# Reordering the end of the attention loop and the start of the expert stage

### What is the reference?

```python
h = concatenate([tokenizer(x), txt], axis=1)                 # 64 x 82 x 256
# attention, 16 heads of 16
xn = layernorm(layernorm(h)); q, k, v = split(xn @ w_qkv + b_qkv)
attn = softmax(q @ k.T * scale + relative_bias)              # per sequence and head, 82 x 82
h = h + (attn @ v) @ w_out + b_out
# experts on the first 2048 tokens' rows, 2 of 8 experts for each token
g = gelu(layernorm(h)[tok] @ w1_A[e].T @ w1_B[e])            # 256 -> 64 -> 1024
y[tok] += weight * (g @ w2_A[e].T @ w2_B[e])                 # 1024 -> 64 -> 256
h = h + y
```

### What does the change do?

The diff touches the order of instructions on three engines, and the order in which psQ's banks are given out. On VectorE, in the last four steps, `normalise(b - 2)` stands between the two halves of `shift`, and behind the loop `own_wb(0)` stands ahead of `normalise(NB - 2)` and `own_wa(0)` behind it. On TensorE, `low(0)` comes behind `turn(NB - 1, 2)`, `weigh(NB - 1)` ahead of `hidden(0)`, and `turn_back(NB - 1)` ahead of `low(1)`. On ScalarE the copies follow that order. No instruction is added or taken away.

```diff
@@ uses
-        uses += earlier[1:2] + [("project", n) for n in projected(b)] + ([("low", 0)] if b == NB else []) + earlier[2:3]
+        uses += earlier[1:2] + [("project", n) for n in projected(b)] + earlier[2:3] + ([("low", 0)] if b == NB else [])
@@ TensorE
             turn_back(NB - 2)
+            turn(NB - 1, 2)
             low(0)
-            turn(NB - 1, 2)
             turn(NB - 1, 3)
             turn_att(NB - 2)
+            weigh(NB - 1)
             hidden(0)
-            weigh(NB - 1)
+            turn_back(NB - 1)
             low(1)
-            turn_back(NB - 1)
             project(NTL - 2)
@@ ScalarE
             copy_probT(NB - 1, 1)
-            copy_t1(0)
             copy_probT(NB - 1, 2)
             copy_probT(NB - 1, 3)
             copy_attT(NB - 2)
+            copy_t1(0)
+            copy_oT(NB - 1)
             gelu(0, 0)
-            copy_oT(NB - 1)
             gelu(0, 1)
@@ VectorE
                 shift(b, 0)
+                if b >= NB - 4:
+                    normalise(b - 2)
                 shift(b, 1)
-                if b >= 2:
+                if 2 <= b < NB - 4:
                     normalise(b - 2)
...
+            own_wb(0, owners[0])
+            normalise(NB - 2)
             own_wa(0, owners[0])
             owners[1] = experts(1)
-            normalise(NB - 2)
-            own_wb(0, owners[0])
             own_wa(1, owners[1])
             normalise(NB - 1)
```

### What does the profiler show before the change?

The page is one execution under the profiler, slowest core; times in us unless marked ns, Lnnn a source line. Parts: engine busy times, 40 slices in busy tenths (PEclk is TensorE's granted clock), DMA queues, the critical chain, the costliest instruction groups (busy, mean ns, idle before and its releaser), DMA issues.

```text
span 624.8 us, 21214 instructions
## 1 busy us (share of the span) xinstructions
PE 582.1 (93%) x8306; PEld 494.5 (79%) x8306; DVE 493.8 (79%) x1023; ACT 386.0 (62%) x867; POOL 318.1 (51%) x407
## 2 busy tenths in 40 slices
PE   9999989899999999999999999999999799999940
PEld 8788868678887878888888888888887678889830
DVE  2665868899898988999998899888887656766517
ACT  1222134267667667777777676776667767777724
POOL 1520520649978577787844335664233367744430
PEclk9999999999999999999999999999999999999985
DMA  8990004111101116114343232212362346754439
GB/s 308 389 344 0 2 9 131 52 45 33 36 28 56 34 47 214 44 56 124 101 138 95 86 94 66 76 54 81 74 107 61 87 105 157 142 125 112 85 122 324
DMA packets 56846, 66.34 MB, mean 106 GB/s; under 512 B 27372, under 2 KB 43116, under 8 KB 56236
## 3 DMA queue, kind: packets, MB, share of 16 engines
q1 hardware_dynamic: 51948, 54.71, 29.8%
q0 software_dynamic: 4800, 10.27, 6.4%
HBM read 36.18 MB, written 18.00 MB: 87 GB/s over the span
## 4 chain that ended last, share of the span: by engine, by line
PE 66%; DVE 7%; issue 4%; DMA 2%; ACT 2%; SPq 0%; POOL 0%; POOLq 0%; DVEq 0%
PE psQ L1359 11%; PE psQ L1327 10%; PE psO L1369 7%; PE psS L1479 7%; PE psS L1350 6%; PE psO L1494 5%; PE psQ L1393 5%; PE psQ L1337 5%; PE psO L1377 4%; DVE mx L1777 2%; PE psQ L1464 2%; DMA prob<-entry_rows 2%; PE psO L1384 1%; PE psQ L1507 1%; DVE qk_space L1765 1%
## 5 line engine op out<-in xcount | busy, mean ns | idle before, releaser
L1619 ACT ACTIVATE probT<-psQ 82x328 f32<-82x328 f32 x256 | 110.1, 438 | 20.7 <-PE psQ L1359 18.3
L1777 DVE TENSOR_REDUCE mx<-psS 82x8 f32<-82x656 f32 x128 | 106.1, 829 | 12.0 <-PE psS L1350 11.6
L1359 PE MATMUL psQ<-ident_all,prob 82*82 82x82 f32 x1024 | 113.5, 236 | 1.3 <-DVE qk_space L1765 0.8
L1359 PEld LDWEIGHTS psQ<-ident_all,prob 82*82 82x82 f32 x1024 | 89.6, 120 | 29.0 <-issue 7.6
L1779 DVE TENSOR_TENSOR prob<-psS,mx 82x656 f32<-82x656 f32 x128 | 107.1, 837 | 4.4
L1611 ACT ACTIVATE prob<-prob 82x656 f32<-82x656 f32 x128 | 94.9, 742 | 4.7 <-DVE prob L1779 3.9
L1198 POOL TENSOR_TENSOR big<-big,po 128x256 f32<-128x256 f32 x41 | 29.9, 730 | 105.3 <-ACT po L1606 104.9
L1327 PE MATMUL psQ<-hT,wqkv 128*128 128x328 f32 (+10 forms) x320 | 80.5, 385 | 0.0
L1815 DVE COPY qk_space<-ex_weights 64x640 f32 x78 | 42.3, 542 | 27.0 <-PE psQ L1507 23.8
L1589 ACT ACTIVATE oT<-psO 128x328 f32<-128x328 f32 x64 | 28.4, 444 | 54.8 <-PE psO L1369 54.8
L1267 POOL DMA_INDIRECT entry_rows<-yv,slot_entry x39 | 39.3, 1007 | 34.8 <-ACT yv L1664 26.6
(11 more groups left out here) (279 smaller groups left out, 1154.4 us busy)
## 6 DMA issues: line engine op xcount, KB each, us to landing
fused_rows<-in_txt SPq DMA_DIRECT2D x1, 4928.0 KB, 18.2
vv<-vs SPq DMA_DIRECT2D x24, 164.0 KB
big<-in_patches SPq DMA_DIRECT2D x2, 1600.0 KB, 11.0
out<-big SPq DMA_DIRECT2D x25, 128.0 KB, 3.8
big<-entry_rows SPq DMA_DIRECT2D x6, 512.0 KB, 6.6
ex_weights<-in_wa SPq DMA_DIRECT2D x8, 320.0 KB, 3.8
ex_weights<-in_wb SPq DMA_DIRECT2D x8, 320.0 KB, 4.9
normed_rows<-yv SPq DMA_DIRECT2D x16, 128.0 KB, 4.3
```

Source lines behind the costliest of these rows:

```text
L1359: mm = te.transpose(bank(("turn", 4 * b + g))[0:T, s * T:s * T + T], prob[:, b % 2, g, s, :], ident_all[0:T, 0:T])
L1619: act.activation(probT[:, b % 2, g, :, :].rearrange("p s t -> p (s t)"), bank(("turn", 4 * b + g))[0:T, 0:4 * T], ACT.Copy).then_inc(S["pr ...
L1777: v.tensor_reduce(mx[:, half, :, :], s4, X, ALU.max).then_inc(S["max_ready"], 1)
```

### How long did it take before?

| | |
|---|---|
| time, median of 3 | 628.04 us (626.61 to 629.08) |
| the profiled execution | 626.78 us, span 624.8 us |
| PE (TensorE matmul) busy | 582.1 us, 93% |
| DVE (VectorE) busy | 493.8 us, 79% |
| ACT (ScalarE) busy | 386.0 us, 62% |
| step 63's scores start | 487.28 us |
| weighted sums of sequence 62 start | 493.03 us |
| first `hidden` starts, after a PE gap of 1.33 us | 498.55 us |
| first `down` starts | 505.12 us |
| PE busy in 490 to 495 and in 495 to 500 | 3.28 us and 3.52 us of 5 |
| granted TensorE clock in 470 to 515 | 1.00 |

### What was predicted before the run?

No engine is full where the change acts; a loop of waits through VectorE, ScalarE and TensorE sets the time. Loop 3.9 + 0.3 = 4.2 us lost, less a little slack, gives 632.0 us, range 628.0 to 634.2.

### Faster or slower?

Change in run time: +1.6%.

The changed kernel took 636.25 us (median of 10 runs, 635.03 to 641.68) against 627.7 us before (10 runs, 626.55 to 629.46). The ratio is 1.0155, with a 95% interval of 1.0122 to 1.0187: slower by 1.6%, clear of the noise. The forecast was 632.0 us, 628.0 to 634.2. The profiled execution took 636.06 us, its span is 633.2 us.

The account below looks back on a forecast made before the run.

Parts of the forecast that it names:

- The last four steps of the loop lose 3.9 us by their waits: Last four attention-loop sequences: division between the score halves adds 0.5 + 1.4 + 0.6 + 0.6, and 0.8 us: 3.9 us.
- one circle of exponential, weighted sums, transposes back, division and second half: Last four sequences: period 1.41 + 1.99 + 0.70 + 1.65, about 5.75 us instead of 5.2; about 6.6 with value projection.
- The hand-over to the expert stage is even, 0.5 us at most: Hand-over: earlier up-projection weights remove most of one wait, the first down-side product waits anew: even, +0.5 us at most.
- a wait of 1.33 us on TensorE: Hand-over: the wait ahead of the up-projection, mostly removed because its expert weights come earlier.
- a new one of 1.3 us: Hand-over: first down-side product behind a division and 0.88 us copy, holding TensorE's last transpose and weighted sums: 1.3 us.
- A little slack taken off: Whole kernel: the full-TensorE expert stage keeps the earlier loss, 4.2 us, less a little for slack.
- The way to a faster kernel: Loop and hand-over: division costs no wait, TensorE saves 0.5 us per sequence, hand-over gives back 1.33 us: 625.5 us.
- that coincidence: Attention loop: transposes back finish about when the first half is shifted, as read in 488 to 490.

### Why was the prediction wrong?

The change made the kernel 8.6 us slower between the medians (636.25 against 627.7 us), from two causes. About 4 us are waits: the division in the middle of the last four softmax steps lengthens the circle through VectorE, ScalarE and TensorE (23.97 us for these steps instead of 19.98). Most of the rest is TensorE's clock, which fell to 0.50 for about 10 us in the profiled execution, behind the idle gaps that the new order opens. With these gaps filled by transposes that nobody reads and the order of the real work unchanged, the clock stayed at 1.00 in the profiled execution, and the kernel took 632.13 us, 4.2 above the kernel before measured beside it (627.9).

- **The last four steps of the loop lose 3.9 us by their waits: right.** The forecast had one circle of exponential, weighted sums, transposes back, division and second half, 5.75 us a step and about 6.6 with the value projection. The trace of the changed kernel has 5.78 and 6.63, and 3.99 us in all; one after the other the steps lost 0.63, 1.44, 0.59 and 1.33 us, where the forecast added up 0.5, 1.4, 0.6 and 1.4. With only the division moved, the kernel took 631.96 us against 628.18. With ScalarE's copies ahead of its second exponential, the sums of the step with the value projection no longer waited, and the next scores started 0.54 us earlier: that part of the circle is shown too.
- **The hand-over to the expert stage is even, 0.5 us at most: right for its waits, wrong for its time.** This is the step that failed. In the changed kernel it took 15.61 us against 12.09, so 3.52 us. With the clock held at 1.00 it took 12.26 us, 0.17 more than before. The forecast added up the new order with durations read where the granted clock was 1.00, and did not ask whether the clock would stay there. The first `hidden` alone, the up-projection's 32 matmuls, took 3.13 us instead of 2.06.
- **The clock was left out.** The forecast gave a wait of 1.33 us on TensorE back and put a new one of 1.3 us in its place, and priced both as lost time only. The new order of the hand-over alone, with a gap of 1.52 us where the clock fell, took 632.01 us against 628.18; filling that gap and the next one brought it to 629.1 us, against 627.9. With only the division moved and the hand-over in its old order, the clock fell as well in the traced execution, and the hand-over took 14.51 us instead of 12.09. The Trainium skill, page "TensorE: Matmul & The Clock Gate", section "A second HAM failure mode: psum-queue depth-cycling", tells of a kernel in which frequent short idles between groups of matmuls made the clock swing between its two levels. The traces agree, with 1.00 and 0.50 as the levels and gaps of up to 2.6 us between the groups.
- **A little slack taken off: wrong.** Nothing was absorbed. The expert stage kept its shift of 7.5 us to its end, and another 0.7 us came in the last transfers, where one wait of 1.02 us is new. Its cause is open: the same wait is 1.01 us with the hand-over alone and 0.29 with the division alone, and with all gaps filled there are two, of 0.85 and 0.39.
- **The way to a faster kernel**, a division that costs no wait because the transposes back end with the first half, did not come about: the division waited 0.71 to 1.40 us in each of the four steps. The forecast had read that coincidence from a step in which the sums started right behind the scores, and the later exponential takes just this away.

What stays open: which gap brings the clock down. In the changed kernel it fell behind the last gap, of 2.24 us; with that gap filled it fell behind one of 1.35 us, which had done nothing before; and with the hand-over alone and its gaps filled it fell behind gaps of 0.73 and 0.49 us that the kernel before has too. With only the division moved, four of five executions kept a mean clock like the kernel before (0.979 to 0.980), while in the fifth the clock fell three times in the last steps and the hand-over and once at 55 us, and it took 638.75 us. Of the ten runs of the changed kernel six lie between 635.03 and 636.33 us and four between 639.26 and 641.68, these at mean clocks of 0.959 to 0.965 where the profiled one has 0.974, so that they seem to have lost the clock more than once; no trace of these was taken. The kernel before may lose it at times as well: in its largest set, of 15 executions, the mean clocks go from 0.983 down to 0.974 and the spans from 624.1 up to 627.9 us, and only one execution, with 0.985, was traced. It was not tried with its own gaps filled.

### What carries over to other kernels?

Before an operation is moved ahead on one engine, follow the whole circle that closes through it: here the divider's input was not ready at its new place, and the half that was pushed back held the exponential, two copies behind it in ScalarE's order, and so the input of the next division. Price a new gap on TensorE twice: once as waiting and once as a clock that may be at half rate for the matmuls behind it; near a place where gaps of about a microsecond follow each other, the second can be nearly as large as the first (here 3.35 us, from 15.61 against 12.26, beside 4.0). To tell the two apart, fill the gaps with transposes or matmuls that nobody reads and see whether the durations return, over several executions, since the clock does not fall in each at the same place.

### What did the runs show of the hardware?

- The clock fell behind rows of gaps none of which was above 2.62 us: in the changed kernel the longest was 2.24 us, with the hand-over alone 1.52, and with its gaps filled 0.73. At 0.50 eight transposes of 82x82 took 1.31 us instead of 0.77, the 32 matmuls of the up-projection 3.1 to 3.8 us (the shorter ones partly at 1.00) instead of 2.06. In one execution of the kernel with only the division moved the clock also fell without a gap, at 55 us, with TensorE busy throughout 50 to 55 us, behind 24 matmuls of a single column; the traced execution of the changed kernel has the same matmuls and no fall there.
- With transposes of the identity in TensorE's gaps, 0.12 us each in a row, the traced execution kept the granted clock at 1.00 through a stretch in which it otherwise fell, with the loop part at 23.97 us as without them. With the hand-over alone and its gaps filled, the clock came back from 0.50 to 1.00 between 497 and 498 us, and TensorE had done nothing but transposes since 493.9.
- The four copies of the second weights on VectorE took 1.98 us in the kernel before, where GpSimd was idle, and 3.29 to 3.37 us ahead of the division, where GpSimd was working at the same time. The Trainium skill, page "SBUF — State Buffer", section "SBUF: two separate sides", says that GpSimd and VectorE, in a mode that uses two ports, lock a shared pair of ports against each other, each for a whole instruction. The longer copies fit that, but no run took GpSimd's work away, so that the cause is not shown. In the changed kernel VectorE was idle for 1.21 us behind these copies, so that they cost nothing there; with ScalarE's order changed they were on the path.
